# A cross-attention, linear-attention and expert layer: weight scales from sums of squares, Wk and Wv split in pieces, and unread matmuls in TensorE's waits

### What is the reference?

```python
# x: (1, 128, 256), ctx: (1, 12544, 256), all float32
# 1. cross attention, 16 heads of 64
q = split_heads(_layernorm(x) @ Wq)          # Wq, Wk, Wv: (256, 1024)
k = split_heads(ctx @ Wk)
v = split_heads(ctx @ Wv)
attn = softmax(einsum('bhld,bhrd->bhlr', q, k) * 64 ** -0.5)
x = x + merge_heads(einsum('bhlr,bhrd->bhld', attn, v)) @ Wo
# 2. linear attention, 16 heads of 16 with 128 features each
q, k, v = split(_layernorm(x) @ W_qkv.T)
q_p, k_p = elu(q @ proj) + 1, elu(k @ proj) + 1
a = q_p @ (k_p.T @ v) / (q_p @ k_p.sum(0) + 1e-8)
x = x + merge_heads(a) @ W_out.T + b_out
# 3. router: top 1 of 16 experts, at most 10 tokens each, then gelu experts
gate_logits = _layernorm(x) @ gate_w.T
combine, mask = _top1_router(gate_logits, 10)
h = gelu(einsum('ecd,edf->ecf', dispatch(mask, tokens), w1))   # w1: (16, 256, 1024)
x = x + einsum('sec,ecd->sd', combine, einsum('ecf,efd->ecd', h, w2))
```

### Which lines change?

The scales of Wq and Wv come from sums of squares: ScalarE squares each weight with an accumulated row sum, TensorE adds the rows over the partitions, and VectorE makes the power of two. Wk keeps its search for the largest magnitude. Wk is split in columns 0 to 255 and 256 to 1023, Wv in two halves of 512 columns; TensorE waits for the pieces one by one. The constants of the scales change accordingly. ScalarE's table for Exp is loaded at the start, two value evictions stand ahead of the first exponentials, and the squares of the second chunk stand behind the first step's keys. `exps` leaves out one wait in the first and the last chunk. In drain, second attention and router TensorE makes 80 matmuls of 128x128 by 128x256 in float16 into PSUM banks that nobody reads then.

```diff
+            def square_weight(n, w, loaded, spare):
+                act.wait_ge(loaded, 16)
+                nc.scalar.activation(spare.rearrange("p k n -> p (k n)"), w.rearrange("p k n -> p (k n)"), ACT.Square,
+                                     accum_out=w_squares[:, n:n + 1]).then_inc(wsq_done, 1)
...
             root(0)
+            act.wait_ge(ids, 1)
+            nc.scalar.activation(alpha[:, 0:1], ones[:, 0:1], ACT.Exp)
...
+            square_weight(0, Wq_sb, s_wq, Wv_part[0])
             act.wait_ge(wscale_ready, 1)
-            nc.scalar.activation(Wk_part[0], Wk_sb, ACT.Copy, scale=w_scale[:, 0:1]).then_inc(whi_ready, 1)
+            for at in WK_COLUMNS:
+                split_weight(0, Wk_part[0], Wk_sb, at)
+            square_weight(1, Wv_sb, s_wv, Wv_part[1])
             act.wait_ge(wscale_ready, 2)
...
+            act.wait_ge(wscale_ready, 3)
+            split_weight(2, Wv_part[0], Wv_sb, WV_COLUMNS[0])
             for n in range(2):
                 act.wait_ge(proj_ready, 3 + n)
...
-            act.wait_ge(wscale_ready, 3)
-            nc.scalar.activation(Wv_part[0], Wv_sb, ACT.Copy, scale=w_scale[:, 2:3]).then_inc(whi_ready, 1)
+            split_weight(2, Wv_part[0], Wv_sb, WV_COLUMNS[1])
...
-                    exps(i, k, par, 0)
-                    exps(i, k, par, 1)
-                    if k == 0 and first:
-                        square(i + 1)
                     if first and k == 0:
-                        for n, (half, j) in enumerate(FIRST_VALUES):
+                        for n, (half, j) in enumerate(FIRST_VALUES[:2]):
+                            take_values(4 + n, FIRST_RING + (4 + n) % RING, half, j)
+                    exps(i, k, par, 0, not (first or last))
+                    exps(i, k, par, 1, not (first or last))
+                    if first and k == 0:
+                        for n, (half, j) in enumerate(FIRST_VALUES[2:], 2):
                             take_values(4 + n, FIRST_RING + (4 + n) % RING, half, j)
                         for half in range(2):
                             take_keys(i, k, half)
+                        square(i + 1)
...
-            def weight_scale(n, most):
+            def scale_of_widest(n, most):
...
+            def scale_of_squares(n, top):
+                ints = w_tmp.bitcast(I32)
+                dve_.wait_ge(wsq_ps, n)
+                link(v.tensor_scalar(w_tmp[:, 1:2], W_SQUARES[n - 1], 1e-30, None, ALU.max))
...
-            weight_scale(0, W_TOP)
-            widest(1, Wq_sb, s_wq)
-            split_weight(0, Wk_part, Wk_sb, 1)
-            weight_scale(1, Q_TOP)
+            scale_of_widest(0, 2.0 ** W_TOP)
+            scale_of_squares(1, Q_TOP)
+            split_weight(0, Wk_part, Wk_sb, WK_COLUMNS[0], 1)
...
+            split_weight(0, Wk_part, Wk_sb, WK_COLUMNS[1], 2)
+            scale_of_squares(2, W_TOP)
...
             for half in range(2):
                 take_keys(-1, HP - 2, half)
-            widest(2, Wv_sb, s_wv)
+            split_weight(2, Wv_part, Wv_sb, WV_COLUMNS[0], 3)
...
-                        split_weight(2, Wv_part, Wv_sb, 2)
                         for n, (half, j) in enumerate(FIRST_VALUES):
                             take_values(4 + n, FIRST_RING + (4 + n) % RING, half, j)
+                        split_weight(2, Wv_part, Wv_sb, WV_COLUMNS[1], 4)
...
+            ones16 = ones[:, :].bitcast(F16)
+            def stay_busy(n, at):
+                for _ in range(n):
+                    mm(bk(at, 2 * P), ones16[:, 0:P], ones16)
...
+            def sum_squares(n):
+                pe.wait_ge(wsq_done, n + 1)
+                mm(W_SQUARES[n], ones[:, :], w_squares[:, n:n + 1]).then_inc(wsq_ps, 1)
...
+                if p == 3:
+                    sum_squares(0)
             pe.wait_ge(wlo_ready, 1)
             pe.wait_ge(ctx_turned[0], 32)
             for n in range(4):
                 keys(n, FIRST_RING + n % RING, 0, n // 2, n % 2)
+                if n == 0:
+                    sum_squares(1)
...
-                        pe.wait_ge(wlo_ready, 2)
+                        pe.wait_ge(wlo_ready, 3)
...
+                        if first and k == 2:
+                            pe.wait_ge(wlo_ready, 4)
...
             pe.wait_ge(s_rest, 16 * (2 + H))
+            stay_busy(6, 6)
             turn_O(0)
...
             weigh(NC - 1, HP - 1)
+            stay_busy(5, 2)
             turn_O(3)
...
             turn_tail(4)
+            stay_busy(14, 2)
             pe.wait_ge(wT_ready, 5)
...
-            ins.then_inc(kv_ps, 1)
+                if g == 3:
+                    ins.then_inc(kv_ps, 1)
+                    stay_busy(12, 3)
+                elif g > 0:
+                    stay_busy(4, 1)
...
+            stay_busy(5, 4)
             pe.wait_ge(atT_ready, 1)
...
+            stay_busy(11, 7)
             transpose_tokens(2, 4)
...
+            stay_busy(7, 7)
             pe.wait_ge(mask_ready, 1)
             mm(bk(6, NE), upper[:, :], lg[:, 4, :]).then_inc(rank_ps, 1)
+            stay_busy(12, 7)
             pe.wait_ge(comb_ready, 1)
```

More of the change, by code:

```diff
@@ L53 @@
 CTX_TOP = 2.0 ** 14
-W_TOP = 2.0 ** 14
-Q_TOP = 2.0 ** 7
-KV_SCALE = 2.0 ** -17
+W_TOP = 14
+Q_TOP = 11
+K_SCALE = 2.0 ** -17
+V_SCALE = 2.0 ** -13
 LOG_PSCALE = 11 * 0.6931471805599453
@@ L183, in perceiver_layer @@
         chsq = column(1)
-        amax = column(3)
-        gmax = column(3)
+        amax = column(1)
+        gmax = column(1)
+        w_squares = column(2)
         w_tmp = column(2)
@@ L251, in perceiver_layer @@
         gmax_ready = sem("gmax_ready")
+        wsq_done = sem("wsq_done")
+        wsq_ps = sem("wsq_ps")
         wscale_ready = sem("wscale_ready")
@@ L388, in perceiver_layer @@
         FIRST_VALUES = [(0, j) for j in range(4)]
+        WK_COLUMNS = slice(0, 2 * P), slice(2 * P, INNER)
+        WV_COLUMNS = slice(0, BANK), slice(BANK, INNER)
+        W_SQUARES = bk(2, 1), bk(3, 1)
         block = ctx.enter_context(nc.Block())
@@ L494, in _ @@
             pool.memset(V_hi[:, :, :, DH:DH + 1], 1.0).then_inc(vone_ready, 1)
-            for n in range(2):
-                pool.wait_ge(amax_ready, n + 1)
-                pool.partition_all_reduce(gmax[:, n:n + 1], amax[:, n:n + 1], P, RMAX).then_inc(gmax_ready, 1)
+            pool.wait_ge(amax_ready, 1)
+            pool.partition_all_reduce(gmax, amax, P, RMAX).then_inc(gmax_ready, 1)
             pool.memset(Oacc[:, :, :], 0.0).then_inc(pool_own, 1)
             pool.memset(bd[:, :, :], 0.0).then_inc(bd_zero, 1)
-            pool.wait_ge(amax_ready, 3)
-            pool.partition_all_reduce(gmax[:, 2:3], amax[:, 2:3], P, RMAX).then_inc(gmax_ready, 1)
             pool.wait_ge(pool_own, 3)
@@ L563, in take_keys, with split_weight @@
                 nc.scalar.activation(key_slot(k)[0][:, half * PART:(half + 1) * PART], bk(ring_bank(k, half), PART),
-                                     ACT.Copy, scale=KV_SCALE).then_inc(hi_done, 1)
+                                     ACT.Copy, scale=K_SCALE).then_inc(hi_done, 1)
             def take_values(n, at, half, j):
                 act.wait_ge(proj_ready, n + 1)
-                nc.scalar.activation(value_at(V_hi, half, j, DH), projected(at), ACT.Copy, scale=KV_SCALE
+                nc.scalar.activation(value_at(V_hi, half, j, DH), projected(at), ACT.Copy, scale=V_SCALE
                                      ).then_inc(hi_done, 1)
+            def square_weight(n, w, loaded, spare):
+                act.wait_ge(loaded, 16)
+                nc.scalar.activation(spare.rearrange("p k n -> p (k n)"), w.rearrange("p k n -> p (k n)"), ACT.Square,
+                                     accum_out=w_squares[:, n:n + 1]).then_inc(wsq_done, 1)
+            def split_weight(n, part, w, at):
+                nc.scalar.activation(part[:, :, at], w[:, :, at], ACT.Copy, scale=w_scale[:, n:n + 1]
+                                     ).then_inc(whi_ready, 1)
             root(0)
+            act.wait_ge(ids, 1)
+            nc.scalar.activation(alpha[:, 0:1], ones[:, 0:1], ACT.Exp)
             act.wait_ge(raw_loaded, 16)
@@ L590, in _, with exps @@
                 nc.scalar.activation(KT[1][0][:, n * PART:(n + 1) * PART], bk(FIRST_RING + (2 + n) % RING, PART),
-                                     ACT.Copy, scale=KV_SCALE).then_inc(hi_done, 1)
-            act.wait_ge(wscale_ready, 3)
-            nc.scalar.activation(Wv_part[0], Wv_sb, ACT.Copy, scale=w_scale[:, 2:3]).then_inc(whi_ready, 1)
-            def exps(i, k, par, e):
+                                     ACT.Copy, scale=K_SCALE).then_inc(hi_done, 1)
+            split_weight(2, Wv_part[0], Wv_sb, WV_COLUMNS[1])
+            def exps(i, k, par, e, in_loop):
                 b, h = k % 2, 2 * k + e
                 if e == 0:
-                    skip_first(act, plo_ready, i * HP + (k - 1))
+                    if in_loop:
+                        act.wait_ge(plo_ready, i * HP + (k - 1))
                     act.wait_ge(negmax_ready, i * HP + (k + 1))
```

(50 more changed lines are left out.)

### What did one profiled run look like?

How to read it: one execution, slowest core, us unless ns; L and a number is a source line. 1 busy time by engine, 2 the same in 40 slices (tenths; PEclk the granted TensorE clock), 3 DMA queues, 4 the chain that set the end, 5 groups by cost and what they waited for, 6 DMA issues and landing times.

```text
span 963.5 us, 24619 instructions
## 1 busy us (share of the span) xinstructions
PE 893.9 (93%) x9284; PEld 502.7 (52%) x9284; DVE 632.0 (66%) x1342; ACT 714.5 (74%) x976; POOL 575.1 (60%) x379
## 2 busy tenths in 40 slices
PE   4699999999999999999999999999999999976688
PEld 3245555555555555555555545555555555555534
DVE  6666767666676676676767767677676776762642
ACT  4587878887788878887788877888778878773432
POOL 2096676855768567586675866758667585562000
PEclk9799999999999999999999999999999999997579
DMA  7069899897998979989599794987959889889997
GB/s 250 1 116 211 160 177 194 150 196 140 174 197 145 200 141 192 188 144 203 106 200 148 134 191 89 207 148 131 199 98 203 143 149 147 161 147 290 395 311 248
DMA packets 501954, 169.15 MB, mean 176 GB/s; under 512 B 461393, under 2 KB 492898, under 8 KB 501858
## 3 DMA queue, kind: packets, MB, share of 16 engines
q1 hardware_dynamic: 501858, 167.70, 86.2%
HBM read 51.92 MB, written 0.13 MB: 54 GB/s over the span
## 4 chain that ended last, share of the span: by engine, by line
PE 64%; ACT 10%; issue 10%; DMA 6%; DVE 5%; POOL 5%; ACTq 0%; DVEq 0%; POOLq 0%; SPq 0%
PE pair L1017 63%; ACT late_mem L600 7%; DMA late_mem<-Pall 5%; POOL Pall L523 4%; ACT Vall L568 1%; POOL late_mem L514 1%; DVE columns L768 1%; DVE Vall L794 1%; DMA late_mem<-in_ctx_dram 1%; PE pair L1261 0%; DVE pair L840 0%; DVE pair L843 0%; ACT late_mem L563 0%; ACT late_mem L558 0%; POOL columns L497 0%
## 5 line engine op out<-in xcount | busy, mean ns | idle before, releaser
L523 POOL TENSOR_TENSOR Pall<-late_mem,Pall 128x1792 f16<-128x1792 f32 x112 | 401.7, 3587 | 235.8 <-ACT Pall L630 122.0
L1017 PE MATMUL pair<-late_mem 128*128 128x448 f16 (+1 forms) x2520 | 531.9, 367 | 10.7 <-DVE late_mem L783 10.3
L1017 PEld LDWEIGHTS pair<-late_mem 128*128 128x128 f16 x2520 | 238.3, 99 | 288.3 <-issue 26.6
L794 DVE SCALAR_TENSOR_TENSOR Vall<-pair,Vall 128x512 f16<-128x512 f32 x196 | 129.0, 687 | 210.4 <-ACT Vall L568 210.4
L600 ACT ACTIVATE late_mem<-pair,negmax,columns 128x896 f32<-128x896 f32 x224 | 233.2, 1096 | 3.7 <-DVE negmax L848 3.4
L563 ACT ACTIVATE late_mem<-pair 128x448 f16<-128x448 f32 x222 | 120.5, 543 | 136.2 <-PE pair L1017 134.9
L630 ACT CAST Pall<-late_mem 128x1792 f16<-128x1792 f32 x112 | 191.1, 1706 | 0.1
L1017 PEld LDWEIGHTS pair<-Vall,late_mem 128*128 128x128 f16 x4704 | 156.4, 98 | 40.0 <-issue 17.7
L1017 PE MATMUL pair<-late_mem,qT 64*128 64x448 f16 (+1 forms) x1408 | 159.5, 365 | 13.5 <-issue 8.1
L1017 PE MATMUL pair<-Vall,late_mem 128*128 128x65 f16 (+1 forms) x4704 | 160.9, 193 | 10.1 <-DMA late_mem<-Pall 5.9
L840 DVE TENSOR_REDUCE pair<-pair 128x1 f32<-128x896 f32 x112 | 122.9, 1097 | 41.8 <-PE pair L1017 41.7
(11 more groups left out here) (170 smaller groups left out, 382.1 us busy)
## 6 DMA issues: line engine op xcount, KB each, us to landing
late_mem<-in_L_ffn_w_dram SPq DMA_DIRECT2D x32, 512.0 KB, 8.4
late_mem<-in_ctx_dram SPq DMA_DIRECT2D x14, 896.0 KB, 6.2
early<-in_L_ffn_w_dram SPq DMA_DIRECT2D x20, 512.0 KB, 5.2
late_mem<-Pall SPq DMA_TRANSPOSE x224, 4.3
Vall<-in_L_ffn_w_dram SPq DMA_DIRECT2D x4, 512.0 KB, 8.8
Pall<-in_L_ffn_w_dram SPq DMA_DIRECT2D x3, 512.0 KB, 11.1
early<-in_L_xattn_Wk_dram SPq DMA_DIRECT2D x1, 1024.0 KB, 7.3
early<-in_L_xattn_Wq_dram SPq DMA_DIRECT2D x1, 1024.0 KB, 9.2
```

The lines of the kernel that those rows point to most:

```text
L523: pool.tensor_tensor(P_part[b][1], P32[b], P_part[b][0], ALU.subtract).then_inc(plo_ready, 1)
L794: v.scalar_tensor_tensor(value_at(V_lo, half, j, DH), projected(at), KV_SCALE, value_at(V_hi, half, j, DH), ALU.mult, ALU.subtract).then_i ...
L1017: return pe.matmul(out_, lhsT, rhs, start=start, stop=stop, skip_group_check=True)
```

### How long did it take before?

| | before |
| --- | --- |
| median of 3 | 960.26 us (959.25 to 961.62) |
| the profiled execution's own time | 965.26 us |
| its span | 963.5 us |
| TensorE matmul busy | 893.9 us (93%) |
| VectorE, ScalarE, GpSimd busy | 632.0, 714.5, 575.1 us |
| chain that ended last, by engine | PE 64%, ACT 10%, issue 10%, DMA 6%, DVE 5%, POOL 5% |
| mean granted TensorE clock | 0.968 |

### What was expected?

It took one chain across the engines to bound the kernel up to the first pass over head pairs, then TensorE; 960.3 - 9 (opening) - 4 (end part) = 947 us, range 940 to 955.

### What happened to the run time?

Run time went down by 1.6%.

The changed kernel takes 945.02 us (944.24 to 946.93), against 960.80 us (959.25 to 961.62) for the kernel before: a ratio of 0.984, 95% interval 0.982 to 0.986, so 13 to 17 us less.

The account below looks back on a forecast made before the run.

Parts of the forecast that it names:

- 9 us from the opening: From the start to the second scores, at 46.51 us before: these start about 9 us sooner and TensorE keeps that lead.
- 4 us from the end part: After the last scores: unread matmuls fill waits and should raise TensorE's clock, counted as minus 4 us.
- First scores unmoved, values right behind them: Opening: first scores stay, since TensorE waits for Wv's squares among the first keys; values follow directly, 7.7 us sooner.
- The table load and the squares leave the way of the evictions: Opening, value evictions: Exp table load and next chunk's squares no longer delay them; second scores about 9 us sooner, values 7.7.
- From the second scores on TensorE keeps the lead: After the opening: TensorE has work enough to keep the opening's lead, minus 9 us.
- about 10 us of faster matmuls: End part: at full clock TensorE's busy work on the chain would fall by perhaps 10 us.
- the weight stream: End part: weights already load at 384 to 405 GB/s, pausing only around 920 to 930 us; can end at most about 5 us sooner.
- The strongest way to the other side: End part: clock stays half, 80 unread matmuls outlast waits by 8 us, opening's lead lost to transposing DMA: 967 us; slower 0.04.

### Why was the prediction right?

The prediction was 947 us: 9 us from the opening and 4 us from the end part. The kernel takes 945.0.

**The main cause: the opening is 10 us shorter, because TensorE no longer waits 7.73 us for VectorE between the first scores and the first values, and no longer runs at half its clock behind that wait.** The second scores start at 36.48 us instead of 46.51. With the unread matmuls taken out, so that only the opening is changed, the kernel still takes 950.9 us against 960.1, 9 us less.

**First scores unmoved, values right behind them.** Right in both times: 24.77 us against 24.69, and values 7.72 us sooner where 7.7 was said. The lead rests on VectorE having less to do: with the two searches put back, both ahead of the first scores, the last keys come 3.5 us later, the second scores 5.9 us later, and the kernel takes 952.4 us. The reason given for the unmoved scores, that TensorE would wait for Wv's squares among the first keys, is not in the trace: their sum runs at 19.55 us with no wait shown ahead of it. TensorE waits for 1.41 us ahead of the last keys, for VectorE's low part of the first keys, and the chain of waits has VectorE busy until then with its share of Wk, the scales and the low part of q.

**The table load and the squares leave the way of the evictions, for a little over 1 us.** This term was mis-sized and its mechanism was another. What lies beyond the 7.7 us is 2.3 us, since the 48 projections between the first and the second scores take 10.5 us instead of 12.8. Before, TensorE waited 7.7 us ahead of them and had a granted clock of 0.50 from 30 to 38 us; after, it has 1.00. The Trainium skill, in "TensorE: Matmul & The Clock Gate", Part 1, says that the clock is halved by default and that activity releases it. These rows agree, at 1.2 GHz behind the wait and 2.4 GHz without it. The order of evictions is not an extra of 1 us but a condition for the whole: with the evictions of the first values put back behind the exponentials and the squares, the second scores fall back by 5.75 us and the kernel takes 951.4 us, since TensorE fills its three banks and waits 3.77 us for one. What the earlier table load adds was not measured by itself. Undone one at a time, the searches (5.9 us), the order (5.75) and the split in pieces (1.5) sum to more than 10 us. They do not add: they lie on one path, and with any of the three undone TensorE waits on it again.

**From the second scores on TensorE keeps the lead.** Right: the lead is 10.0 us at the second and at the third scores, and the loop from the second to the last chunk takes 709 to 710 us in the trace after and in four of the five experiments.

**The end part gives 4 us.** The size is right: 100.4 us from the last scores to the end became 96.2, and without the unread matmuls it is 99.9; in all five traces with them it is 95.3 to 98.1. The reason was right only in part. The prediction let about 10 us of faster matmuls be held to about 5 by the weight stream. In the trace after, TensorE does not wait for a load from the first expert product on; its waits there are for ScalarE and VectorE, 0.7 us at the longest. So the stream did not set the 4.2 us. It stands close behind, though: with the two searches put back TensorE waited 1.42 us for the last expert weights, and with eight of the unread matmuls taken out 0.40 us. What was missing from the 10 us in this trace are gains that did not come or were paid back. The projections gained 1.9 us and the way from the second attention through the router 3.0 us, both with the clock back at 1.00, and every trace with unread matmuls shows these two. The stage of the sum over k_p and v lost 1.3 us: its clock stays at 0.50 from 880 to 885 us, and 20 unread matmuls run there at half the clock. The experts took 39.2 instead of 40.1 us, but in the five traces with unread matmuls they took 37.5 to 40.7, and that sum's stage 11.2 to 12.8, so one trace does not settle either of these two. The drain gained nothing.

**What is left.** 10.0 and 4.2 us are 14.2; the medians say 15.8 with an interval of 13.4 to 17.1, so nothing more has to be explained. The strongest way to the other side that the prediction named, unread matmuls that outlast their waits at half the clock, did happen in that one stage of this trace, at 1.3 us instead of 8. Its total, given as 967 us, should have been 968: 960.3 and 8, with no lead left.

### What carries over to other kernels?

Follow the first wait of the busiest engine back to the instruction that stands in the way on another engine's queue, and then ask which buffers fill when that wait goes: here the shorter VectorE queue was worth its 10 us only together with evictions moved ahead of the exponentials. A long wait of TensorE can cost twice, once as idle time and once in the granted clock behind it, so price a removed wait by both: here 7.7 us and 2.3. A short one need not: the wait of 1.41 us ahead of the last keys left them at 1.31 us. Fill waits with unread matmuls only where TensorE waits for another engine, read stage by stage whether the clock followed, and read it in several traces, since a stage can vary by more than the filler is worth.

### What did the runs show of the hardware that was not expected?

A busy share of TensorE near 100% did not go with a full clock: from 880 to 885 us it is busy for 5.00 of 5 us at a granted clock of 0.50. The same stage, with the same instructions, differed from trace to trace: the sum over k_p and v with its unread matmuls and the 64 products behind it took 11.2 us in one trace and 12.8 in three. And the same loop over chunks, unchanged, took 709.2 to 712.1 us in six traces and 714.7 in that of the kernel before; one lost stretch there is a wait of 2.55 us that the profile puts down to nothing, with scores that take 2.42 instead of 1.31 us behind it.
